# The last layer's stage opened in another order, with two PSUM banks in turn, its square roots taken at other places, and the end of the last block done by halves

## What was changed

The finishing steps of layer 3's last block are dealt out anew: the sum and `fin_a` come among the first three masks and comb before the first pair of layer 4, and the later steps are spread out by one or two pairs. The second bank alternates between `ACC` and `PSF` from the start; comb, tp and l3w take turns in it as users like the others. The square roots and scalings of blocks 0 to 5 move from the last block of layer 4 into the one before; block 6 has its own root in the last. Behind the last pair, the copy of PST is halved between ScalarE and VectorE, TensorE writes the halves to the bank in two pieces, squares move to ScalarE by halves, and the output leaves in two transfers, on ScalarE's queue and SyncE's.

```diff
             due("ACT", c, "tx", k, r)
             due("DVE", c, "sum", k, r)
-            due("PE", c + 3, "comb", k, r)
-            due("DVE", c + 5, "fin_a", k, r)
-            due("ACT", c + 5, "relu", k, r)
-            due("DVE", c + 6, "length", k, r)
-            due("ACT", c + 6, "root", k, r)
-            due("DVE", c + 7, "fin_b1", k, r)
-            due("DVE", c + 8, "fin_b2", k, r)
-            due("ACT", c + 8, "square", k, r)
-            due("DVE", c + 9, "fin_b3", k, r)
-            due("ACT", c + 9, "root", k, r)
-            due("DVE", c + 10, "fin_c", k, r)
-            due("PE", c + 11, "tp", k, r)
-            due("ACT", c + 11, "keep_x", k, r)
-            due("ACT", c + 12, "tt", k, r)
-            due("PE", c + 13, "l3w", k, r)
+            due("DVE", c, "look", 6, 0)
+            due("DVE", c, "look", 6, 1)
+            due("DVE", c, "fin_a", k, r)
+            due("DVE", c, "look", 6, 2)
+            due("PE", c, "comb", k, r)
+            due("ACT", c + 1, "relu", k, r)
+            due("DVE", c + 2, "length", k, r)
+            due("ACT", c + 3, "root", k, r)
+            due("DVE", c + 4, "fin_b1", k, r)
+            due("DVE", c + 5, "fin_b2", k, r)
+            due("ACT", c + 6, "square", k, r)
+            due("DVE", c + 7, "fin_b3", k, r)
+            due("ACT", c + 8, "root", k, r)
+            due("DVE", c + 9, "fin_c", k, r)
+            due("PE", c + 10, "tp", k, r)
+            due("ACT", c + 10, "keep_x", k, r)
+            due("ACT", c + 11, "tt", k, r)
+            due("PE", c + 12, "l3w", k, r)
             due("ACT", c + 13, "s_hi", k, r)
             due("DVE", c + 14, "s_lo", k, r)
...
     c = n_pairs + (NB - 1) * NPR - 1
-    due("DVE", c + 11, "out_var", 6, NB - 1)
-    due("ACT", c + 9, "out_root", 6, NB - 1)
-    for I in range(NB - 1):
-        due("DVE", c + 14 + 2 * I, "out_scale", 6, I)
+    due("DVE", c + 10, "out_var", 6, NB - 2)
+    due("ACT", c + 12, "out_root", 6, NB - 2)
+    due("DVE", c + 14, "out_scale", 6, NB - 2)
+    due("DVE", c + 10 - NPR, "out_var", 6, NB - 3)
+    due("ACT", c + 12 - NPR, "out_root", 6, NB - 3)
+    for I in range(NB - 2):
+        due("DVE", c + 14 - NPR + 3 * I, "out_scale", 6, I)
     due("DVE", n_all - 3, "out_z", 6, NB - 1)
...
-    psf_from = max(c for c in at_c["DVE"] for step, k, r in at_c["DVE"][c] if step == "s_lo") + 1 - n_pairs
-
-    second_bank, bank_before, last_in = {}, {}, {}
-    turn = 0
-    for u in range(-1, NB * NPR):
-        users = [("second", u + 1)] if u + 1 < NB * NPR and chunks_of(u + 1) == 2 else []
-        users += [("rows", I) for step, k, I in (at_c["PE"].get(n_pairs + u, ()) if u >= 0 else ()) if step == "rows"]
-        for user in users:
-            turn = 0 if u + 1 < psf_from else 1 - turn
-            second_bank[user], bank_before[user] = turn, last_in.get(turn)
-            last_in[turn] = user
-    second_bank["rows", NB - 1], bank_before["rows", NB - 1] = 1 - turn, last_in[1 - turn]
+    bank_users = [("comb", 0), ("second", 0)]
+    for u in range(NB * NPR):
+        if u + 1 < NB * NPR and chunks_of(u + 1) == 2:
+            bank_users.append(("second", u + 1))
+        bank_users += [(step, r) for step, k, r in at_c["PE"].get(n_pairs + u, ()) if step in ("tp", "l3w", "rows")]
+    bank_users.append(("rows", NB - 1))
+    second_bank = {user: (n + 1) % 2 for n, user in enumerate(bank_users)}
+    bank_before = {user: bank_users[n - 2] if n > 1 else None for n, user in enumerate(bank_users)}
+
+    def by_chunks(bank):
+        return bank.rearrange("p (q n) -> p q n", q=Q)
+
+    def support_bank(r):
+        return by_chunks(second_banks[second_bank["l3w", r]]) if r == NB - 1 else PSF
+
+    def scaled_rows(r):
+        return slice(0, (NB - 2) * Q) if r == NB - 3 else gs(r)
...
@@ end of the SyncE queue
+            sp.wait_ge(out_ready, NB + 1)
+            sp.dma_start(out[NB - 1, :, qh(1)], O[:, gh(1), :]).then_inc(out_last, 16)
...
@@ end of ScalarE
-            evacuate_out(NB - 1)
+            act.wait_ge(weigh_done, NB * NCH)
+            act.wait_ge(rows_done, NB - 1)
+            nc.scalar.copy(OT[:, 0:HALF], out_acc[:, 0:HALF]).then_inc(ot_done, 1)
             nc.scalar.activation(spare[:], w_bias[:], ACT.Sqrt, scale=0.0)
-            out_root(slice((NB - 1) * Q, G))
+            for half in range(2):
+                act.wait_ge(rows_used, NB + half)
+                nc.scalar.activation(sq[:, qh(half)], O[:, gh(half), :], ACT.Square).then_inc(sq_done, 1)
+            out_root(gs(NB - 1))
             act.wait_ge(out_ready, NB)
-            act.dma_start(out[NB - 1], O[:, gs(NB - 1), :]).then_inc(out_last, 16)
-            act.wait_ge(out_last, 16)
+            act.dma_start(out[NB - 1, :, qh(0)], O[:, gh(0), :]).then_inc(out_last, 16)
+            act.wait_ge(out_last, 32)
             act.wait_ge(out_all, 16 * (NB - 1))
...
@@ VectorE: the step "look" calls mask(r), and the masks at the last pair go
-                    if c == n_pairs - 1:
-                        for u in range(LOOK):
-                            mask(u)
...
@@ end of VectorE
-            out_a(NB - 1)
-            dve.wait_ge(rows_used, NB)
-            link(tt(sq[:], O[:, gs(NB - 1), :], O[:, gs(NB - 1), :], ALU.mult))
-            out_d(NB - 1)
+            dve.wait_ge(weigh_done, NB * NCH)
+            dve.wait_ge(rows_done, NB - 1)
+            copy(OT[:, HALF:BLK], out_acc[:, HALF:BLK]).then_inc(ot_late, 1)
+            bank = second_banks[second_bank["rows", NB - 1]]
+            for half in range(2):
+                dve.wait_ge(rows_done, NB + half)
+                tt(O[:, gh(half), :], bank[:, half * HALF:half * HALF + Q // 2 * D].rearrange(
+                    "p (q d) -> p q d", q=Q // 2), O[:, gh(half), :], ALU.add).then_inc(rows_used, 1)
+            for half in range(2):
+                dve.wait_ge(sq_done, len(squares) + half + 1)
+                last = nc.vector.tensor_reduce(RS[:, gh(half)], sq[:, qh(half)], AX, ALU.add)
+            link(last)
             out_var(gs(NB - 1))
             rooted()
             link(nc.vector.reciprocal(RD[:, gs(NB - 1)], RD[:, gs(NB - 1)]))
-            out_scale(NB - 1)
+            for half in range(2):
+                tt(O[:, gh(half), :], O[:, gh(half), :], RD[:, gh(half)].unsqueeze(2).broadcast_to(
+                    [P, Q // 2, D]), ALU.mult).then_inc(out_ready, 1)
...
@@ TensorE
                     if (k, r) == (5, NB - 1):
-                        pe.wait_ge(psf_free, psf_put["comb", k, r])
-                        transpose(PSF_flat, xr).then_inc(tp_done, 1)
+                        bank_free(("tp", r))
+                        transpose(second_banks[second_bank["tp", r]], xr).then_inc(tp_done, 1)
...
                 before = bank_before[user]
                 if before is None:
-                    if second_bank[user] == 0:
-                        for counter, n in readers(*holder[last_acc]):
-                            pe.wait_ge(counter, n)
-                    else:
-                        pe.wait_ge(psf_free, psf_put["l3w", 5, NB - 1])
+                    for counter, n in readers(*holder[last_acc]):
+                        pe.wait_ge(counter, n)
                 elif before[0] == "second":
                     pe.wait_ge(wt_done, tile_no(before[1], 1) + 1)
+                elif before[0] == "rows":
+                    pe.wait_ge(rows_used, before[1] + 1)
+                elif before[0] == "tp":
+                    pe.wait_ge(tt_done, tps["tp", 5, before[1]])
                 else:
-                    pe.wait_ge(rows_used, before[1] + 1)
+                    pe.wait_ge(psf_free, psf_put[before[0], 5, NB - 1])
...
+            def last_rows_out():
+                bank_free(("rows", NB - 1))
+                for half, there in enumerate((ot_done, ot_late)):
+                    pe.wait_ge(there, 1 if half else NB)
+                    for q in range(half * (Q // 2), (half + 1) * (Q // 2)):
+                        at_col = half * (HALF - Q // 2 * D) + q * D
+                        last = mm(second_banks[second_bank["rows", NB - 1]][:, at_col:at_col + D],
+                                  OT[:, q * P:(q + 1) * P], both[:], start=True, stop=True)
+                    last.then_inc(rows_done, 1)
```

More of the change, by code:

```diff
@@ L172, in graph_layers @@
     edge_clear, edge_done = sem("edge_clear"), sem("edge_done")
+    ot_late = sem("ot_late")
     ot_done, rows_done, rows_used = sem("ot_done"), sem("rows_done"), sem("rows_used")
@@ L194, in gs, with qh, gh @@
         return slice(I * Q, (I + 1) * Q)
+    def qh(half):
+        return slice(half * (Q // 2), (half + 1) * (Q // 2))
+    def gh(half):
+        return slice((NB - 1) * Q + half * (Q // 2), (NB - 1) * Q + (half + 1) * (Q // 2))
     pairs, acc_of, group_end, row_end, group_order = [], {}, {}, {}, []
@@ L602, in step @@
                     act.wait_ge(tp_done, tps["tp", k, r])
-                    src = PSF_flat if (k, r) == (5, NB - 1) else PST
```

(38 more changed lines are left out.)

## What the kernel has to compute

```python
support = input @ weight
mask = (adj != 0)
rank = cumsum(mask, axis=1); deg = rank[:, -1:]
k = minimum(deg, 100); pos = rank - (deg - k)
w = mask * where(pos > 0, 0.5 ** (k - pos), 0.0)
out = w @ support + bias          # then x = layernorm(x + out)
```

## Baseline

| what | value |
|---|---|
| time, median of 3 runs | 2907.8 us (2906.5 to 2908.22) |
| profiled execution: its own time / its span | 2913.75 us / 2910.8 us |
| TensorE busy | 2767.7 us (95%) |
| VectorE busy | 1974.7 us (68%) |
| ScalarE busy | 1655.1 us (57%) |
| mean granted TensorE clock | 0.991 |
| DMA, mean over the span | 396 GB/s, 1152.25 MB |
| chain that ended last, by engine | PE 76%, DMA 15%, DVE 3%, ACT 3%, issue 2% |

### Profiler output for the unedited kernel

How to read it: one execution, slowest core, us unless ns; L and a number is a source line. 1 busy time by engine, 2 the same in 40 slices (tenths; PEclk the granted TensorE clock), 3 DMA queues, 4 the chain that set the end, 5 groups by cost and what they waited for, 6 DMA issues and landing times.

```text
span 2910.8 us, 33477 instructions
## 1 busy us (share of the span) xinstructions
PE 2767.7 (95%) x12834; PEld 1739.6 (60%) x12834; DVE 1974.7 (68%) x1982; ACT 1655.1 (57%) x1676; POOL 15.6 (1%) x31
## 2 busy tenths in 40 slices
PE   8999999999999999999999999999886999999997
PEld 3446566775678875788847888543333455455544
DVE  2125366875788876889848899532114799999997
ACT  1125355663567754677725777311004788888887
POOL 0000000000000000000000000000000000000000
PEclk9999999999999999999999999999998999999999
DMA  9999999999999999999999999999998899999996
GB/s 358 415 421 396 398 405 421 404 411 393 421 408 368 376 384 422 419 381 376 377 409 404 384 376 376 398 421 421 421 421 341 325 411 420 421 420 421 420 421 249
DMA packets 160077, 1152.25 MB, mean 396 GB/s; under 512 B 18144, under 2 KB 18384, under 8 KB 20656
## 3 DMA queue, kind: packets, MB, share of 16 engines
q1 hardware_dynamic: 158464, 1147.21, 97.4%
q0 software_dynamic: 1088, 2.48, 0.2%
q10 hardware_dynamic: 368, 0.43, 0.0%
HBM read 1147.95 MB, written 2.10 MB: 395 GB/s over the span
## 4 chain that ended last, share of the span: by engine, by line
PE 76%; DMA 15%; DVE 3%; ACT 3%; issue 2%; SPq 0%; DVEq 0%; ACTq 0%
PE ACC L1041 27%; DMA raw<-in_at 15%; PE ACC L1048 13%; PE ACC L1029 13%; PE ACC L1183 7%; PE PST L1216 7%; PE PSF L1183 3%; ACT Wf L534 2%; DVE M L742 1%; DVE lo L729 1%; PE PSF L1128 1%; DVE M L737 1%; PE PSF L1132 1%; DMA raw<-in_at_tail 1%; PE PSF L1151 1%
## 5 line engine op out<-in xcount | busy, mean ns | idle before, releaser
L729 DVE TENSOR_TENSOR lo<-raw,hi 128x1024 fp32r<-128x1024 f32 x896 | 1048.0, 1220 | 293.3 <-ACT hi L521 288.8
L521 ACT CAST hi<-raw 128x1024 fp32r<-128x1024 f32 x896 | 896.9, 1049 | 496.7 <-issue 253.4
L1041 PE MATMUL ACC<-hi,T 128*128 128x512 f32 x3584 | 892.2, 391 | 12.7 <-ACT hi L521 8.6
L1041 PEld LDWEIGHTS ACC<-hi,T 128*128 128x128 f32 x3584 | 669.4, 188 | 172.9 <-issue 32.9
L1029 PE MATMUL ACC<-raw,XF 128*64 128x512 f32 x2816 | 646.9, 600 | 44.0 <-DMA raw<-in_at 41.6
L534 ACT ACTIVATE Wf<-ACC,w_bias 128x1024 fp32r<-128x1024 f32 x399 | 436.8, 1115 | 105.4 <-PE ACC L1183 84.1
L1048 PE MATMUL ACC<-lo,T 128*128 128x512 f32 x1792 | 483.7, 391 | 2.0 <-DVE lo L729 1.4
L1029 PEld LDWEIGHTS ACC<-raw,XF 128*64 128x64 f32 x2816 | 187.7, 137 | 440.1 <-issue 334.4
L1048 PEld LDWEIGHTS ACC<-lo,T 128*128 128x128 f32 x1792 | 335.2, 188 | 77.7 <-DVE lo L729 9.0
L1216 PE MATMUL PST<-Wf,S 128*128 128x512 f32 x1024 | 336.8, 449 | 0.6 <-ACT Wf L534 0.3
L737 DVE TENSOR_SCALAR M<-raw 128x2048 bf16<-128x2048 f32 (+1 forms) x264 | 313.2, 1188 | 25.1 <-DMA raw<-in_at_tail 25.1
(11 more groups left out here) (177 smaller groups left out, 1085.6 us busy)
## 6 DMA issues: line engine op xcount, KB each, us to landing
raw<-in_at SPq DMA_DIRECT2D x832, 1024.0 KB, 8.9
raw<-in_at_tail SPq DMA_DIRECT2D x256, 1024.0 KB, 10.6
raw<-in_at_tail SPq DMA_DIRECT2D x8, 512.0 KB, 10.0
SV<-in_x_cols SPq DMA_DIRECT2D x8, 256.0 KB, 18.9
out<-O POOLq DMA_DIRECT2D x7, 256.0 KB, 6.5
out<-O ACTq DMA_DIRECT2D x1, 256.0 KB, 2.0
w_sb<-in_w POOLq DMA_DIRECT2D x3, 64.0 KB, 8.4
bias<-in_bias_rows ACTq DMA_DIRECT2D x1, 128.0 KB, 9.3
```

The lines of the kernel that those rows point to most:

```text
L521: nc.scalar.copy(hi[:, n % NH, s], raw[:, c % NR, s]).then_inc(hi_done, 1)
L729: tt(lo[:, c % NR, s], raw[:, c % NR, s], hi[:, n % NH, s].bitcast(f32), ALU.subtract).then_inc(lo_done, 1)
L1041: ins = mm(acc[:, part], w, hi[:, n % NH, s, part], start=p.opens and s == 0 and i == 0, stop=False)
```

## On the chip

The kernel now needs 0.75% less time.

The changed kernel took 2884.9 us (median of 4 runs, 2884.51 to 2886.85), the kernel before 2907.15 us (4 runs beside it, 2905.42 to 2908.22): the ratio is 0.9925, 95% interval 0.9908 to 0.9943, some 22 us faster. I had forecast 2870 us, 38 us faster, with a range of 2862 to 2885; the ratio applied to the 2907.8 us that the forecast started from gives 2886.

A forecast was written before the change was run, and what follows sets the result against it. The prediction took the adjacency's stream to bound layer 4: 30 (opening) + 4.6 (roots) + 8 (lag) = 43 us, less 6 still lost, plus 1 (end), so 38 us off 2907.8, about 2870 us, range 2862 to 2885.

The forecast's parts named there:

- one bank makes each pair wait for ScalarE's exponential: Layer 4's opening: with one second bank TensorE idles 0.79 us before 1.47 us of products, so masks and buffer refills fall behind.
- layer 4 is bound by the stream: Layer 4 once it runs: the adjacency's stream is the bound, 419 GB/s at a DMA share of 1.01 over 500 us.
- the stream's lost time (30 us): Layer 4's opening, while layer 3's last block is finished: 80 us at 261 GB/s against 419 lose 30 us of stream.
- let the buffers absorb later stalls: Layer 4: seven buffers absorb a lag of some pairs before the stream stops, so the later roots' stalls cost nothing.
- The 8 us of lag: End of layer 4: data ended near 2886, the last mask began at 2893.95; these 8 us were to be recovered.
- The opening's remainder: Layer 4's opening: about 6 us still lost to finishing steps on VectorE, roots stalling ScalarE, and tp and l3w bank turns.
- the strongest way to the other side: Opening: tp and l3w bank turns serialise it as badly as one bank, the added root stalls two blocks; about 2915 us.
- The roots: Window with the big square root, 395 GB/s: 4.6 us recovered, later roots finding their variance ready instead of waiting 3.35 us.
- The end by halves: Behind the last pair: halving shortens a serial chain of copy, row products, sums and scaling by about 1 us.

## Afterwards

### Why the prediction was right about the place and wrong about the size

**What made the kernel faster.** The last layer's opening, the first of its eight blocks, fell from 115.25 to 94.49 us, 20.8 of the 25.75 us that the layer got shorter between the two traces. Put into the old kernel alone, the new opening (order and both banks) gave 2892.3 us where the old kernel took 2911.1 us. Within it, the new order is worth 13.1 us (with the order but one bank the block took 102.12 us) and the second bank 7.6 us. With only the sum, comb and fin_a (the closing sum of layer 3, TensorE's product on it and VectorE's first step behind) done ahead of the layer's first pair, and one bank, the block took 104.43 us: 10.8 us. The clock moves these shares by up to 2 us: the same opening took 94.49 us where TensorE's granted clock was 0.76 in the first 20 us (2200 to 2220 in the trace), and 92.62 us where it was 1.00. The rest of the gain is a root that finds its variance ready (3.4 us net) and the last block's end by halves (1.6 us). That the opening pays, and that one bank makes each pair wait for ScalarE's exponential, was forecast rightly.

**The step that failed: "layer 4 is bound by the stream".** I had read 419 GB/s at a DMA share of 1.01 as the bound, priced the opening by the stream's lost time (30 us), let the buffers absorb later stalls, and counted on 8 us by which the engines were behind their data at the end. With half of every load left out, layer 4 took 684.6 us in place of 684.9, and its steady blocks 80.84 us each, as in the kernel before and in the changed one, to within 0.02 us. The engines set the pace of this layer, and they wait on each other; the stream merely kept up. The opening's price came out near all the same, because a stream that runs at the engines' pace loses the same time as they do: the lost bytes tell how long a stall was, and not who is the bound. What follows from that, term by term:

- *The 8 us of lag* were not won: sized 8, measured 0. The changed kernel's last mask started at 2867.47, while the stream had moved all but its last remnant by 2860 (from there on only 13 GB/s moved, the output among them): still more than 7 us behind. Engines that need 80.84 us a block however much is loaded ahead can't catch up.
- *The opening's remainder* was mis-sized: 6 us allowed, 13.65 us left (94.49 against a steady block's 80.84). The net gain was put at 30 - 6 = 24 us and came to 20.8. Most of the remainder is what I had named as the strongest way to the other side, the turns of tp and l3w (the transpose and the support product of layer 3's last block) in the second bank: without them on TensorE the block took 83.53 us where with them it took 92.62 us at the same clock. Of these 9.1 us 4.2 are the two steps' own rows on TensorE and some 5 are waits; the changed kernel's rows show 5.5 us of TensorE waiting for a bank there. It held in part, and my 6 us were too few for it.
- *The roots* were put at 4.6 us and brought 3.4 (between 2.1 and 5.0 over the traces, by the clock). The mechanism (the variance ready, no wait of 3.35 us on ScalarE) was right: TensorE's wait fell from 5.53 to about 2.2 us. But the buffers absorbed nothing of it: moving six blocks' scaling and adding a root cost block 7 7.0 us, and 6.9 with half of every load left out. With one root in the last block, its variance ready, the two last blocks took 167.65 us together in place of 170.98, and of 169.34 in the one kernel with two roots whose clock stayed at full speed behind both.
- *The end by halves* was put at 1 us and brought 1.6 (16.85 to 15.23 us from the last mask to the end; 15.2 to 15.8 over the six traces with the new end).

Measured in the traces, -3.2 (opening), -8 (lag), -1.2 (roots) and +0.6 (end) lead from the forecast's 38 us to 26; the medians' difference is 22. The profiled execution of the kernel before took 2913.75 us, 6.6 above its median, so a part of the 26 is the spread of single executions.

**What the forecast could have read.** If layer 4 had waited for data, its masks would have: the old profile's costliest groups show VectorE idle before the masks 25.1 us for their loads in 264 masks, of which 22.62 are the first one, before the layer began, and 1.26 each the next two. Before, and then after:

```profile
L737 DVE TENSOR_SCALAR M<-raw 128x2048 bf16<-128x2048 f32 (+1 forms) x264 | 313.2, 1188 | 25.1 <-DMA raw<-in_at_tail 25.1
...
L762 DVE TENSOR_SCALAR M<-raw 128x2048 bf16<-128x2048 f32 (+1 forms) x264 | 313.2, 1188 | 0.6 <-DMA raw<-in_at_tail 0.6
L767 DVE CAST M<-ACC 1x1024 bf16<-1x1024 f32 x128 | 154.4, 1206 | 28.0 <-PE ACC L1221 27.3
L767 DVE CAST M<-PSF 1x1024 bf16<-1x1024 f32 x128 | 154.5, 1207 | 27.3 <-PE PSF L1221 27.0
```

In the changed kernel it is 0.6 us for data against 54 us for TensorE (L767 copies the row of counts that the next product needs), in the one place where the stream enters the engines. The Trainium skill, in "Perfetto Trace Analysis", section "Identifying Performance Opportunities", judges DMA by its share of HBM bandwidth and calls the engine with the highest utilization the most contended. By that rule DMA is the one to look at here (419 GB/s at a share of 1.01), and halving its load changed nothing: the measurement decides, and a high rate says only that the stream is not far behind. Its section "Engine Utilization" puts a core's 16 DMA engines at about 435 GB/s together; 421 GB/s is 97% of that, which agrees with a stream that has hardly any room. A block's bytes over a steady block's 80.84 us are 421.6 GB/s, so faster engines would meet the stream at once, an estimate from these two numbers; it was not tried.

### What to carry to other kernels

Name the bound by who waits where data enter the engines, not by how busy the DMA is: a stream can run at its full rate because the engines ask for just that much. If the engines set the pace, full buffers don't absorb a stall, and moving work from one busy block into another gained nothing here; shorten a wait or drop it. At a seam between two stages, put the old stage's last dependent steps where the engine is idle anyway, and price every extra user of a rotating bank: two of them cost 9 us here, half of it waiting.

### What the runs showed of the hardware that was not expected

The distances between the ends of blocks without a stall repeat to about 0.02 us across different kernels, executions and loads (80.84 to 80.86 us in eight traces, the half-loaded one among them), while whole executions of one kernel differ by up to 9 us. The blocks with a stall do not repeat like this: they moved with TensorE's clock. In the changed kernel the mean granted clock fell to 0.90 and 0.93 in the two 10 us windows from 2735 on (the root's 2.18 us of idle time ended at 2741.89), and block 7 took 87.84 us. In the kernel without the transpose and support product on TensorE it stayed at full speed (2.4 GHz) after the same idle time, which ended at 2732.25, and the block took 86.21 us:

```profile
2735.00:2745.00 10.00, 7.82 (x30) 3.73 (x29) 8.42 (x9) 9.73 (x10) 0.58 (x1) 0.90 1.02 421
2745.00:2755.00 10.00, 9.70 (x40) 5.20 (x40) 8.90 (x9) 7.66 (x8) 0.55 (x1) 0.93 0.99 392
```

```profile
2735.00:2745.00 10.00, 9.71 (x45) 5.47 (x44) 10.00 (x10) 9.08 (x10) 0.55 (x1) 1.00 1.01 419
```

The first two windows are the changed kernel's, the third is the other's. The other traces with two roots agree: with half of every load left out, and with one bank, the clock fell and block 7 took 87.77 and 87.82 us; with one bank and only the first steps moved it fell behind the second root instead, and blocks 7 and 8 took 86.19 and 84.65 us, where the changed kernel's block 8 took 83.14 us at full speed. The same stall of 2.2 us so costs 1.5 or 1.6 us more where the clock falls behind it. The opening shows it too: in four kernels with the same opening the first block took 94.49, 94.22, 93.11 and 92.62 us at a clock of 0.76, 0.83, 0.83 and 1.00 in the first 20 us. A change of 2 us in a block with a stall is told from the clock only with the granted clock beside it.

A switch of ScalarE's tables took 1.28 us each way in every trace:

```profile
2737.87 1.28 ACT L565 ACT_TABLE_LOAD   x1
2739.16 0.24 ACT L565 ACTIVATE RD<-RS 128x48 f32<-128x48 f32 x1
2739.42 1.28 ACT L554 ACT_TABLE_LOAD   x1
```

so a root among exponentials cost 2.8 us of ScalarE. The Trainium skill, "ScalarE: Activation LUTs", section "Table sets: the hidden batching unit", gives about 5.3 us for the two loads of such a pair of functions, and the page counts a drain of the engine with each load in that. By the rows the loads are 2.56 us, with no gap behind either (the root starts 1.29 us after its load did, the next exponential 1.30 us), and the rows decide. Its rule to do all of one set before switching agrees with the runs: with one root the last two blocks took 167.65 us, with two 169.34 us at the same full clock.
